# The first recurrence step of a group moves behind the chain's products and becomes two 32-column tiles

## The edit

The first step of a group (slot 4Q) is issued after the chain's products, directly ahead of the values, and it is given as two matmuls with 32 output columns each, as the second step (slot 4Q + 1) already is. The third and the fourth step stay as they are, and so does the order on ScalarE and VectorE.

```diff
             def scan(i):
                 if i in SCAN_AT:
-                    state_step(*SCAN_AT[i], i % 4 == 1)
+                    state_step(*SCAN_AT[i], i % 4 < 2)
...
                 if Q:
                     turn_weights(Q - 1, 3)
+                chains.at(2 * Q)
                 scan(4 * Q)
-                chains.at(2 * Q)
                 if Q:
                     values(Q - 1)
                 scan(4 * Q + 1)
```

## The program it belongs to

```python
scores = jnp.einsum('bqhd,bkhd->bhqk', q, k) * (1.0 / np.sqrt(HD))
attn = jax.nn.softmax(scores, axis=-1)
out = jnp.einsum('bhqk,bkhd->bqhd', attn, v)
...
U = (xn @ W_in.T + b_in) @ Bmat            # 512 rows, 4 batches, 64 states

def step(s, u_t):
    s = jax.nn.silu(s @ A.T) + u_t
    return (s, s)
_, states = jax.lax.scan(step, jnp.zeros((4, 64)), U.transpose(1, 0, 2))
ssm_out = jnp.einsum('tbs,sh->bth', states, Cmat)
```

## Where the time went without the edit

| what | value |
|---|---|
| median of 3 runs | 1494.03 us (1493.83 to 1496.16) |
| profiled execution's span | 1494.3 us, 36099 instructions |
| TensorE matmuls busy | 1342.6 us (90%) |
| TensorE weight loads busy (they overlap matmuls) | 998.5 us (67%) |
| VectorE busy | 1043.2 us (70%) |
| ScalarE busy | 1033.7 us (69%) |
| chain that ended last | PE 59%, DVE 18%, ACT 12%, issue 11% |
| tanh of the scanned steps, L821 | x384, 167 ns each |

### One profiled run, no edit

How to read it: one execution, slowest core, us unless ns; L and a number is a source line. 1 busy time by engine, 2 the same in 40 slices (tenths; PEclk the granted TensorE clock), 3 DMA queues, 4 the chain that set the end, 5 groups by cost and what they waited for, 6 DMA issues and landing times.

```text
span 1494.3 us, 36099 instructions
## 1 busy us (share of the span) xinstructions
PE 1342.6 (90%) x13436; PEld 998.5 (67%) x13436; DVE 1043.2 (70%) x2335; ACT 1033.7 (69%) x3188; POOL 203.5 (14%) x313
## 2 busy tenths in 40 slices
PE   8999899988998889999888999998899999888755
PEld 6788666656676556777666667776676777666644
DVE  4776747766787878677787877878787777787300
ACT  4566677757777777777777777777877777777322
POOL 2000111110002320000232000023200000520000
PEclk9999999999999999999999999999999999999755
DMA  9222210004221212112011211201121121110100
GB/s 300 78 96 99 83 79 2 1 1 140 60 86 30 58 58 86 37 56 81 30 58 58 60 56 58 86 30 49 56 70 58 39 77 58 30 59 2 43 0 14
DMA packets 69885, 90.44 MB, mean 61 GB/s; under 512 B 5520, under 2 KB 58896, under 8 KB 69328
## 3 DMA queue, kind: packets, MB, share of 16 engines
q1 hardware_dynamic: 69600, 87.87, 18.3%
q0 software_dynamic: 112, 0.26, 0.1%
HBM read 71.33 MB, written 16.78 MB: 59 GB/s over the span
## 4 chain that ended last, share of the span: by engine, by line
PE 59%; DVE 18%; ACT 12%; issue 11%; POOL 1%; DMA 0%; ACTq 0%; DVEq 0%; SPq 0%; POOLq 0%
PE ps L1366 12%; PE ps L1740 11%; PE ps L1380 8%; PE ps L1373 7%; PE ps L1769 6%; DVE arena L1315 6%; ACT arena L829 4%; PE ps L1814 3%; PE ps L1443 2%; PE ps L1567 2%; PE ps L1584 2%; DVE arena L988 2%; ACT R L889 2%; DVE nmax L1295 1%; DVE nmax L1298 1%
## 5 line engine op out<-in xcount | busy, mean ns | idle before, releaser
L1366 PE MATMUL ps<-W,arena 128*128 128x128 f32 x2896 | 427.0, 282 | 11.3 <-ACT arena L829 8.3
L829 ACT ACTIVATE arena<-ps,nmax 128x512 f32<-128x512 f32 x640 | 434.6, 686 | 3.5 <-DVE nmax L1295 3.3
L1366 PEld LDWEIGHTS ps<-W,arena 128*128 128x128 f32 x2896 | 318.8, 144 | 160.5 <-issue 129.6
L836 ACT COPY arena<-ps 128x512 f32<-128x512 f32 x320 | 187.2, 585 | 217.7 <-PE ps L1366 211.9
L1295 DVE TENSOR_REDUCE nmax<-ps 128x1 f32<-128x512 f32 x320 | 206.0, 686 | 105.4 <-PE ps L1740 74.5
L1315 DVE COPY arena<-ps 128x512 f32<-128x512 f32 x320 | 213.6, 687 | 25.5 <-issue 10.8
L1740 PE MATMUL ps<-W,arena 32*128 32x512 f32 x1280 | 183.4, 640 | 37.4 <-DVE arena L1315 35.8
L1769 PE MATMUL ps<-arena 128*32 128x128 f32 x5120 | 173.8, 277 | 24.8 <-ACT arena L836 24.5
L1298 DVE TENSOR_REDUCE nmax<-ps 128x2 f32<-128x1024 f32 x160 | 193.8, 1211 | 0.0
L1769 PEld LDWEIGHTS ps<-arena 128*32 128x32 f32 x5120 | 130.6, 110 | 61.4 <-ACT arena L836 49.6
L442 POOL TENSOR_TENSOR st<-st,W 128x1 f32<-128x1 f32 x80 | 44.2, 553 | 907.5 <-DVE st L919 898.3
(11 more groups left out here) (249 smaller groups left out, 1748.6 us busy)
## 6 DMA issues: line engine op xcount, KB each, us to landing
W<-keys SPq DMA_DIRECT2D x48, 512.0 KB, 3.7
arena<-values SPq DMA_DIRECT2D x48, 512.0 KB, 5.0
keys<-W SPq DMA_DIRECT2D x16, 448.0 KB, 3.0
values<-W SPq DMA_DIRECT2D x16, 448.0 KB, 3.6
W<-keys SPq DMA_DIRECT2D x16, 256.0 KB, 2.8
arena<-values SPq DMA_DIRECT2D x16, 256.0 KB, 3.3
W<-in_pack SPq DMA_DIRECT2D x1, 3180.0 KB, 10.4
CX<-in_ctx SPq DMA_DIRECT2D x4, 512.0 KB, 11.4
```

The costliest lines, as they stand in the source:

```text
L829: nc.scalar.activation(Pr[:, a, :], ps[:, a, :], ACT.Exp, bias=nmax[:, u % 32:u % 32 + 1], accum_out=den[:, u % 32:u % 32 + 1]).then_inc(s ...
L836: nc.scalar.copy(PT[:, (4 * Q + a) % 8, :, :].rearrange("p k n -> p (k n)"), psT).then_inc(sem("u_ev_act"), 1)
L1366: ins = nc.tensor.transpose(dst[:, k * P:(k + 1) * P], src[:, k * P:(k + 1) * P], ident)
```

## Expected

Where attention and recurrence run together, a loop of waits through TensorE, ScalarE and VectorE was taken to bound the kernel, no engine alone. 60 x 0.45 = 27 us, 1494 + 27 = 1521 us, range 1498 to 1535.

## Timing with the edit

Run time went up by 1.2%.

| what | before | after |
|---|---|---|
| median | 1493.95 us (4 runs) | 1512.52 us (1510.93 to 1513.8, 4 runs) |
| ratio after / before | | 1.012, 95% interval 1.0105 to 1.0134 |
| profiled execution's span | 1494.3 us | 1512.2 us |
| ScalarE idle ahead of a tanh (L821) | 12.4 us | 44.0 us |
| VectorE idle ahead of its half step (L1278) | 65.6 us | 99.1 us |

What follows compares the result with a forecast made beforehand.

Steps and rivals of the forecast that it cites:

- The step's matmul was done 0.40 us ahead of its tanh: First step in groups with chain products: matmul ready 0.40 us early; behind the products, tanh and exponentials start about 0.7 us later.
- Groups without products do not change: Where no products stand between, the first step's matmul stays hidden behind ScalarE's copy and nothing changes.
- 60 of the 96 groups with a first step have products: Estimate of how many groups pay the delay: 384 scanned steps mean 96 first steps, 60 with products.
- 0.45 of the 0.7 us reaches the time: Cost taken per group with products: 0.45 us of the 0.7, as some products are shorter and some groups have ScalarE slack.
- The values lose nothing: TensorE's values lose nothing, the 32-column form being no less work; unchanged tile shape ahead may save 0.1 us a group.
- The strongest way to the other side: Exponentials have enough slack ahead of the next transposes, the delay disappears, 0.1 us less in 96 groups: 1485 us; faster 0.1.

## Looking back

### Why the prediction was right, and where its terms were off

The prediction was 1521 us (+27 us), slower with a chance of 0.83; measured were 1512.52 us against 1493.95 us (+18.6 us), inside its range of 1498 to 1535 us. The mechanism was right; the number is nearer than its terms, as two of them were off in opposite directions. The main cause is the place of the step. The tanh of a group's first step stands ahead of the exponentials on ScalarE. Behind 1.1 us of products the step's matmul comes too late for it, so ScalarE stands still for 0.46 us in a typical group (one whose products are four matmuls of 256 columns); the exponentials and the second step follow later, then VectorE's copies and the next scores. With the place changed and the form left alone the kernel took 1509.44 us against 1495.53 us (ratio 1.0105, of 1.012 for the whole change). With the same work at the new place but nothing waiting for it, the ratio was 1.0005.

Point by point:

- **The step's matmul was done 0.40 us ahead of its tanh; behind the products, tanh and exponentials start about 0.7 us later.** Right. In the typical group the tanh moved from 2.24 to 2.81 us after the start of the scores (+0.57). Over all 74 groups that have both a step and other work in the products' place (in one of them transposes only) the mean is 0.65 us. With the step issued in the middle of the products the tanh of the typical group moved by 0.07 us and the ratio was 0.9996: that used little more than the head start.
- **Groups without products do not change.** Right: 21 groups with a step and no products are 0.00 us longer each.
- **60 of the 96 groups with a first step have products.** Too few. It was an estimate without a count; the two traces show 74 among the 95 with a step in the 117 intervals compared.
- **0.45 of the 0.7 us reaches the time.** Too much, and the term that missed most. Measured were 18.8 us over 74 groups, 0.25 us each. The products that delay the step also keep TensorE busy, so that in most of these groups ScalarE had been waiting for TensorE, and that wait takes up part of the delay. With four matmuls of 256 columns (L1380) it waited 0.15 us for the values, and a tanh 0.56 us late costs 0.30 us in a typical group. With two products in the group a tanh 1.5 us late costs 0.25 us in six of nine groups, where ScalarE had waited 1.13 us ahead of the second tanh, and 0.85 us in the three where it had no such wait. With half a product it had no wait either and nothing is absorbed: 0.13 us late, 0.14 us longer. The two errors partly cancel: 60 x 0.45 = 27 us forecast, 74 x 0.25 = 19 us measured.
- **The values lose nothing; the unchanged tile shape ahead of them may save 0.1 us a group.** The saving did not come. The values do start earlier, at 2.55 us in place of 2.75 us after the scores, but nothing comes of it, because the end is then set by ScalarE. The form itself costs. With the form changed and the place kept the kernel took 1498.42 us against 1495.53 us, ratio 1.0031, with the step 0.10 us later and the group 0.13 us longer. At the new place the narrow step begins 2.53 us after the scores and the wide one 2.44; the tanh is at 2.81 in place of 2.75 us, and the group 0.05 us longer. The Trainium skill says, under "TensorEngine Tiling (Array Packing)", Key Properties, that "Mode switching requires drain". The 0.10 us by which the first narrow tile behind wide work starts later agrees with it; no run here shows the drain itself. At the old place the form adds a change to narrow tiles and one back; at the new place it only moves, ahead of the step, the change that the values need anyway.
- **A step that the prediction left out.** It left out that the first step's matmul may itself wait. In three groups it waits 0.49 us for VectorE's half of the step before, and then it holds back the products behind it:

```profile
1093.00 0.39 PE L1723 MATMUL ps<-R,at 128*128 128x4 f32 x2 [0.49 <-DVE R L1278]
1093.24 1.14 PE L1373 MATMUL ps<-arena,W 128*128 128x128 f32 x8
```

That is the kernel before. With the products ahead of the step this wait is filled, and these three groups are 0.45 us shorter each. This is the one gain of the move, 1.3 us in all against some 20 us of loss.
- **The strongest way to the other side: the delay disappears in the exponentials' slack, 1485 us.** This way to the other side did not happen. Part of the delay does disappear, as said, but of the 74 groups 70 are longer, three are the ones with the gain above, and one, with transposes only, is unchanged.

What stays open: the order on ScalarE and VectorE was left as it is in every kernel tried, so the way of the 0.30 us behind the first tanh is read from the trace alone. In the typical group exponentials and VectorE's maximum both start late by the same amount. The trace speaks for the exponentials: ScalarE has no idle time from the first tanh to the second, while VectorE, done with its maximum, still stands idle for 0.27 us until the second tanh. Behind it VectorE runs without a pause to the copies that the next scores wait for. That ScalarE's former waits are what absorbs the rest of a delay is likewise read from the traces, and no kernel tested it.

### What to carry to other kernels

A small step whose result another engine takes in program order, ahead of work that it could already do, has a deadline: read how long the result lies ready before it is taken, here 0.40 us, and move the step by no more than about that. Work that was moved ahead of it cost nothing up to that point (0.44 us later, ratio 0.9996) and cost time beyond it, and how much depended on whether the other engine had itself been waiting in those groups; count and price the groups by kind, since one kind here absorbed all but a sixth of its delay and another none. Place narrow tiles beside other narrow tiles of the same shape: between two runs of wide ones they made a group 0.13 us longer here, directly ahead of other narrow ones 0.03 us, as added work that nothing waited for.

### What the runs showed of the hardware that was not expected

Two 32-column tiles between 128-column transposes and 128-column products lengthened TensorE's way by 0.14 us (values at 2.89 in place of 2.75 us after the scores), though the four narrow matmuls are shown with 0.23 us against 0.28 us for the two wide ones.

One interval after, among those with four L1380 matmuls, is 1.35 us longer and not 0.30. TensorE's granted clock was 0.50 there in the 2.5 us shown below, the lower of its two levels of 1.2 and 2.4 GHz, and the scores took 2.09 us in place of 1.14. In the 7.5 us ahead of them, at a mean granted clock of 0.96, TensorE had been busy for 5.84 us. Columns: busy us of PE, PEld, DVE, ACT and POOL, granted clock, DMA share, GB/s.

```profile
1360.00:1367.50 7.50, 5.84 (x76) 4.58 (x69) 4.50 (x10) 7.33 (x19) 0.00 (x0) 0.96 0.01 2
1367.50:1370.00 2.50, 2.50 (x13) 0.98 (x12) 1.53 (x7) 0.65 (x2) 0.55 (x1) 0.50 0.00 0
```

The stretch begins in the interval ahead, which is 0.33 us longer in place of 0.10. Without it the loss over the 117 intervals would be about 1.3 us smaller, 17.5 us in place of 18.8. The trace before has such a stretch as well, ahead of these intervals: from 551.2 to 553.7 us its granted clock was 0.50, the scores also took 2.09 us, and the kernel after, at a granted clock of 1.00 in the same work, was 1.4 us shorter.

So the two whole spans carry about the same of it, and only the comparison by intervals has to allow for it. Such stretches came at other places in other traces. With the place changed alone, two groups around 1090 us and one interval around 1131 us are longer for it, and the kernel takes 119.0 us behind its last scores at a mean granted clock of 0.56, where the kernel before takes 113.6 us at 0.60. That trace is the slowest of its four runs (1516.86 us).
